# Position terms, last-layer weights and image similarities of a four-layer token tower: work moved between engines, similarities on two row groups

## The edit

Five things change.

- Layer 1 feed-forward: the sum of the first two expert pairs is made by GpSimd instead of VectorE, and two `stay_busy` matmuls stand ahead of the token sums.
- Layer 2 attention: the copies into `pos_bd` stand ahead of the square root `root("x5")` on ScalarE.
- The shift by 4 is made by two scaled copies on ScalarE and a sum on GpSimd, the shift by 2 on GpSimd, and the shift by 1 as two fused operations of VectorE in `shift`.
- The transposes of `w1s` and of the last `w2`, with ScalarE's copies, stand inside layer 2 attention, behind the values' product, in place of half of the 16 `stay_busy` matmuls there.
- Layer 3 attention: `fn` holds the normalized features twice, so that its transpose `ft` fills 128 partitions, and each similarity matmul uses 64 of them, lower and upper in turn (before: 128, of which 64 were zero). The four results of `att @ f` lie in one bank, and VectorE finishes them together.

```diff
 # ScalarE
-            root("x5")
-            table_for(ACT.Exp)
             act.wait_ge(sem("pos_mm"), 1)
             for h in range(HEADS4):
                 ...  # copies into pos_bd
+            root("x5")
+            table_for(ACT.Exp)
             for n, c in enumerate((1, 0)):
                 evac(qk4[:, c, :], bank[3 + c][:, :], "qk2_mm", n + 1, "qk2_ready")
             evac(qk4[:, 2, :], bank[5][:, :], "qk2_mm", 3, "qk2_ready")
+            by_place = bank[0][:, 0:Q * HEADS4 * 2 * SEQ].rearrange("p (b r) -> p b r", r=2 * SEQ)
+            for n, step in enumerate((4, 0)):
+                evac(moved[:, n, :, :], by_place[:, :, step:step + 11], "p2_mm", 1, "p2_parts", ACT.Identity,
+                     scale=bits[:, 1 - n, 0:1])
             evac(v4[:, :, :], tiles(5, P), "qk2_mm", 4, "v2_ready")
+            evac(w1s_t[0:D, 0:NODES], bank[3][0:D, 0:NODES], "w1s_tr", 1, "w1s_ready")
+            evac(w2e_t[:, 0, :], bank[4][:, :], "w2e_tr", 1, "w2e_t_ready")
+            for odd in range(2):
+                ...  # two tails of w2e_t
...
             root("x6")
             table_for(ACT.Gelu)
-            evac(w1s_t[0:D, 0:NODES], bank[3][0:D, 0:NODES], "w1s_tr", 1, "w1s_ready")
-            evac(w2e_t[:, 0, :], bank[5][:, :], "w2e_tr", 1, "w2e_t_ready")
-            for odd in range(2):
-                ...
             evac(xt[6][0:D, :], bank[2][0:D, :], "x6_tr", 1, "x6t_ready")
...
-            evac(ft[0:D, :], bank[2][0:D, :], "f7_tr", 1, "f7t_ready")
+            evac(ft[:, :], bank[2][:, :], "f7_tr", 1, "f7t_ready")

 # GpSimd
+            pool.wait_ge(sem("f1_gated"), 2)
+            pool.tensor_tensor(features1[:, 0, :], features1[:, 0, :], features1[:, 1, :], ALU.add)\
+                .then_inc(sem("f1_first_sum"), 1)
+            centre(hs[4], "x5")
+            pool.wait_ge(sem("p2_parts"), 2)
+            link(pool.tensor_tensor(moved[:, 1, :, :], moved[:, 1, :, :], moved[:, 0, :, :], ALU.add))
+            link(pool.tensor_scalar(moved[:, 0, :, 0:9], moved[:, 1, :, 2:11], bits[:, 1, 1:2], None, ALU.mult))
+            link(pool.tensor_scalar(moved[:, 2, :, 0:9], moved[:, 1, :, 0:9], bits[:, 0, 1:2], None, ALU.mult))
+            pool.tensor_tensor(moved[:, 2, :, 0:9], moved[:, 2, :, 0:9], moved[:, 0, :, 0:9], ALU.add)\
+                .then_inc(sem("posadd_ready"), 1)

 # VectorE
                 if extra is not None:
-                    link(dve.tensor_tensor(c, c, extra, ALU.add))
+                    for n in range(2):
+                        link(dve.scalar_tensor_tensor(out=c, in0=extra[:, :, n:n + SEQ], scalar=bits[:, n, 2:3], in1=c,
+                                                      op0=ALU.mult, op1=ALU.add))
...
             for i in range(NE // 2):
                 gated1(i)
-                if i >= 2:
-                    a_pair, b_pair = (0, 1) if i == 2 else (2, 3)
-                    dve.tensor_tensor(features1[:, a_pair, :], ..., features1[:, b_pair, :], ALU.add)
+            dve.tensor_tensor(features1[:, 2, :], features1[:, 2, :], features1[:, 3, :], ALU.add)
...
-            dve.wait_ge(sem("p2_mm"), 1)
-            for n, (step, to) in enumerate(((4, moved[:, 1, :, :]), (2, moved[:, 2, :, 0:9]), (1, posadd[:, :, :]))):
-                ...  # two operations for each shift
...
-            scaled(fn[:, :, 0:D], 0, "f7", "f7_ready")
+            scaled(fn[:, :, 0:2 * D], 0, "f7", "f7_ready")
             link(dve.tensor_scalar(inner[:, :, :], fn[:, :, 0:D], 0.8, None, ALU.mult))
-            for q in range(Q):
-                dve.wait_ge(sem("sim_av"), q + 1)
-                sim = bank[SIM_BANKS[q]]
-                link(dve.reciprocal(st[:, 0, q:q + 1], sim[:, D:D + 1]))
-                last = dve.scalar_tensor_tensor(out=inner[:, q, :], in0=sim[:, 0:D], scalar=st[:, 0, q:q + 1],
-                                                in1=inner[:, q, :], op0=ALU.mult, op1=ALU.add)
+            dve.wait_ge(sem("sim_av"), 1)
+            sim = tiles(0, D + 1)
+            link(dve.reciprocal(st[:, 0, :], sim[:, :, D]))
+            link(dve.tensor_tensor(sq[:, :, :], sim[:, :, 0:D], bc(st[:, 0, :], 2, D), ALU.mult))
+            link(dve.tensor_tensor(inner[:, :, :], inner[:, :, :], sq[:, :, :], ALU.add))

 # TensorE
+            pe.wait_ge(sem("f1_gated"), 2)
+            stay_busy(1, 2)
             pe.wait_ge(sem("two_i_ready"), 2)
...
+            def heads_turned():
+                ...  # 2 transposes of w1s into bank 3; then, behind p2_parts, 8 of w2 into banks 4 and 0
...
                 if name == "a2":
+                    heads_turned()
+                    pe.wait_ge(sem(values), 1)
+                    stay_busy(5, 8)
+                    pe.wait_ge(sem("w1s_ready"), 1)
+                    pe.wait_ge(sem("w2e_t_ready"), 3)
...
-                last = pe.transpose(bank[3][0:D, c * P:c * P + n], w1s_nat[0:n, c, :], ident[0:n, 0:n])
-            stay_busy(4, 9)
-                    last = pe.transpose(bank[5 + c][0:n, tok(k)], w2e_nat[:, k, h0:h0 + n], ident[:, :])
+            stay_busy(4, 13)
...
             for q in range(Q):
-                pe.matmul(bank[3 + q][:, :], ft[:, tok(q)], ft[:, :], start=True, stop=True)\
+                rows = upper if q % 2 else lower
+                pe.matmul(bank[3 + q][:, :], ft[rows, tok(q)], ft[rows, :], start=True, stop=True)\
                     .then_inc(sem("sim_mm"), 1)
```

More of the change, by code:

```diff
@@ L85, in vit_tower @@
                           "pads_zeroed", "same_lt_ready", "lower8_ready", "pos_bd_zeroed",
-                          "w13_ends_zeroed", "w2e_tails_zeroed", "ft_zeroed"),
+                          "w13_ends_zeroed", "w2e_tails_zeroed"),
             "normed": ("x1_ready", "x2_ready", "x3_ready", "x4_ready", "x4n_ready", "x5n_ready",
@@ L93, in vit_tower @@
             "features_by_dve": ("x5nt_ready", "x8nt_ready", "x9nt_ready"),
+            "marks_by_pool": ("f1_first_sum", "posadd_ready"),
             "marks_by_dve": ("pair_rows_ready", "f1_bias_ready", "r1_gates", "r1_parts", "r1_parts_t", "f1_row_by_dve",
@@ L246, in vit_tower @@
         yacc = sb("yacc", [P, Q, D])
-        posadd = sb("posadd", [P, Q * HEADS4, SEQ])
         pos_bd = sb("pos_bd", [P, HEADS4, 2 * SEQ])
-        fn = sb("fn", [P, Q, D + 1])
+        fn = sb("fn", [P, Q, 2 * D + 1])
         table_probe = sb("table_probe", [1, 32])
@@ L269, in over_experts @@
             over_pairs(eng, step, NE // 2)
-        SIM_BANKS = (0, 1, 2, 7)
         IMG_ORDER = (0, 2, 1, 3)
@@ L420, in _ @@
             pool.memset(pos_bd[:, :, :], 0.0).then_inc(sem("pos_bd_zeroed"), 1)
-            pool.memset(fn[:, :, D:D + 1], 1.0 / (1.0 - 0.8)).then_inc(sem("fn_ones"), 1)
+            pool.memset(fn[:, :, 2 * D:2 * D + 1], 1.0 / (1.0 - 0.8)).then_inc(sem("fn_ones"), 1)
             def centre(src, name):
@@ L435, in _ @@
             pool.memset(w2e_t[:, 1, :], 0.0).then_inc(sem("w2e_tails_zeroed"), 1)
-            pool.memset(ft[:, :], 0.0).then_inc(sem("ft_zeroed"), 1)
-            for n in range(1, 6):
+            for n in range(1, 4):
                 centre(hs[n], f"x{n + 1}")
+            pool.wait_ge(sem("f1_gated"), 2)
[8 more added lines that the diff above has]
+                .then_inc(sem("posadd_ready"), 1)
+            centre(hs[5], "x6")
             for q in range(2):
@@ L616, in _ @@
             evac(qk4[:, 2, :], bank[5][:, :], "qk2_mm", 3, "qk2_ready")
+            by_place = bank[0][:, 0:Q * HEADS4 * 2 * SEQ].rearrange("p (b r) -> p b r", r=2 * SEQ)
+            for n, step in enumerate((4, 0)):
+                evac(moved[:, n, :, :], by_place[:, :, step:step + 11], "p2_mm", 1, "p2_parts", ACT.Identity,
+                     scale=bits[:, 1 - n, 0:1])
             evac(v4[:, :, :], tiles(5, P), "qk2_mm", 4, "v2_ready")
+            evac(w1s_t[0:D, 0:NODES], bank[3][0:D, 0:NODES], "w1s_tr", 1, "w1s_ready")
+            evac(w2e_t[:, 0, :], bank[4][:, :], "w2e_tr", 1, "w2e_t_ready")
+            for odd in range(2):
+                evac(w2e_t[odd * D:odd * D + TAIL, 1, 0:NE // 2 * D].rearrange("p (k c) -> p k c", c=D),
+                     bank[0][0:TAIL, :].rearrange("p (k e c) -> p k e c", e=2, c=D)[:, :, odd, :], "w2e_tr", 2,
+                     "w2e_t_ready")
             def attention4(name):
@@ L630, in _ @@
             table_for(ACT.Gelu)
-            evac(w1s_t[0:D, 0:NODES], bank[3][0:D, 0:NODES], "w1s_tr", 1, "w1s_ready")
-            evac(w2e_t[:, 0, :], bank[5][:, :], "w2e_tr", 1, "w2e_t_ready")
-            for odd in range(2):
-                evac(w2e_t[odd * D:odd * D + TAIL, 1, 0:NE // 2 * D].rearrange("p (k c) -> p k c", c=D),
-                     bank[6][0:TAIL, :].rearrange("p (k e c) -> p k e c", e=2, c=D)[:, :, odd, :], "w2e_tr", 2,
-                     "w2e_t_ready")
             evac(xt[6][0:D, :], bank[2][0:D, :], "x6_tr", 1, "x6t_ready")
@@ L656, in _ @@
             evac(z_t[:, 0, :], bank[0][:, :], "z_tr", CHUNKS, "z_t_ready")
-            act.wait_ge(*nth("ft_zeroed"))
```

(74 more changed lines are left out.)

## The computation

```python
# layer 2 attention: scores with a relative-position term, 4 heads of 16
score = (q + u) @ k.T + shift((q + v) @ pos.T)     # then softmax(score / 4) @ v
# layer 2 ffn: a tree of 255 nodes; node choices are x @ w1s.T, outputs use w2s
# layer 3 attention over all tokens of the image set
f = feats / max(norm(feats), 1e-12)
att = softmax(f @ f.T)                               # 512 x 512
c = 0.8 * f + 0.2 * (att @ f)
out = c / max(norm(c), 1e-12)
# layer 3 ffn: eight experts with w1, w2, w3 (hidden 170), two chosen per token
```

## Where the time went without the edit

| what | value |
|---|---|
| time, median of 3 runs (lowest, highest) | 283.88 us (283.83, 285.57) |
| profiled execution, its own time / its span | 285.75 us / 284.3 us |
| busy: TensorE / VectorE / ScalarE / GpSimd | 92% / 47% / 40% / 7% |
| chain that ended last: TensorE / VectorE / ScalarE | 67% / 21% / 5% |
| mean granted TensorE clock | 0.988 |
| granted clock, in 40 slices | 9 in all but the eighth (49.8 to 56.9 us), which has 5 |
| TensorE's work on the chain from 120.98 to 127.45 us | 6.4 us |

### Its profile

One profiled execution on the slowest core, in us unless ns is written; L12 is line 12 of the kernel. 1 busy time (PEld: TensorE's weight loads), 2 busy tenths in 40 slices (PEclk: granted clock), 3 DMA queues, 4 the chain that ended last, 5 costly groups with the idle time before them and its releaser, 6 DMA issues.

```text
span 284.3 us, 3846 instructions
## 1 busy us (share of the span) xinstructions
PE 261.9 (92%) x1430; PEld 140.0 (49%) x1430; DVE 133.3 (47%) x393; ACT 114.8 (40%) x217; POOL 21.3 (7%) x44
## 2 busy tenths in 40 slices
PE   5998899989999978797889999999999999899995
PEld 1563575447753345375454444444465545553322
DVE  6236737597162471833951111113280767454442
ACT  4256564357569833345621111111046020629400
POOL 8103100000000000000000000000130000003200
PEclk9999995999999999999999999999999999999999
DMA  7924059997000000000000000000000000000000
GB/s 141 196 78 106 10 119 218 200 209 130 2 0 0 1 2 0 0 2 0 0 2 0 0 0 0 0 2 0 0 1 1 2 0 0 2 0 0 0 2 20
DMA packets 31895, 10.30 MB, mean 36 GB/s; under 512 B 30431, under 2 KB 31558, under 8 KB 31878
## 3 DMA queue, kind: packets, MB, share of 16 engines
q1 hardware_dynamic: 31526, 9.59, 19.4%
q10 hardware_dynamic: 352, 0.48, 0.7%
HBM read 9.93 MB, written 0.13 MB: 35 GB/s over the span
## 4 chain that ended last, share of the span: by engine, by line
PE 67%; DVE 21%; ACT 5%; DMA 3%; issue 3%; SPq 0%; DVEq 0%; ACTq 0%
PE bank L1615 19%; PE bank L1223 5%; PE bank L1728 3%; DMA region_a<-in_x_dram 3%; PE bank L1730 3%; PE bank L1481 3%; DVE comp L873 3%; PE bank L1606 2%; PE bank L1263 2%; PE bank L1456 2%; PE bank L1550 2%; DVE wide L903 2%; PE bank L1402 1%; PE bank L1747 1%; PE bank L1679 1%
## 5 line engine op out<-in xcount | busy, mean ns | idle before, releaser
L1223 PE MATMUL bank<-other_b,ident_b 128*128 128x512 bf16 x250 | 64.4, 404 | 5.2 <-POOL other_b L408 3.3
L460 ACT ACTIVATE region_b<-bank 128x512 f32<-128x512 f32 (+3 forms) x53 | 29.3, 572 | 72.1 <-PE bank L1606 48.5
L1615 PE MATMUL bank<-w2s,region_b 128*128 128x512 f32 (+1 forms) x120 | 54.0, 592 | 0.0
L1223 PEld LDWEIGHTS bank<-other_b,ident_b 128*128 128x128 bf16 x250 | 24.7, 104 | 35.1 <-issue 7.9
L1615 PEld LDWEIGHTS bank<-w2s,region_b 128*128 128x128 f32 x120 | 21.6, 190 | 21.5 <-issue 21.5
L1084 DVE TENSOR_TENSOR region_b<-x,upath 128x512 f32<-128x512 f32 x17 | 11.7, 692 | 38.7 <-PE bank L1606 38.3
L472 ACT ACT_TABLE_LOAD x21 | 26.9, 1283 | 1.8 <-PEq L1793 1.4
L460 ACT ACTIVATE region_a<-bank 128x512 f32<-128x512 f32 (+2 forms) x22 | 12.3, 599 | 10.5 <-DVE region_a L1055 2.9
L427 POOL TENSOR_TENSOR xc<-mv,h 128x256 f32<-128x256 f32 x8 | 4.9, 615 | 131.2 <-DVE var L741 127.6
L1606 PEld LDWEIGHTS bank<-ident,region_b 128*128 128x128 f32 x68 | 8.3, 141 | 9.5 <-issue 7.4
L1194 DVE TENSOR_TENSOR region_b<-region_a,bank 128x512 f32<-128x512 f32 (+1 forms) x12 | 7.5, 681 | 10.9 <-PE bank L1728 7.0
(11 more groups left out here) (323 smaller groups left out, 371.0 us busy)
## 6 DMA issues: line engine op xcount, KB each, us to landing
w2s<-in_L_ffn_w2s_dram SPq DMA_DIRECT2D x2, 2032.0 KB, 18.9
region_a<-in_x_dram SPq DMA_DIRECT2D x4, 448.0 KB, 8.8
f_w<-in_L_ffn_W_dram SPq DMA_DIRECT2D x4, 256.0 KB, 5.6
w_nat<-in_L_ffn_w_dram SPq DMA_DIRECT2D x2, 256.0 KB
region_c<-in_L_tok_weight_dram ACTq DMA_DIRECT2D x1, 400.0 KB, 4.6
w2e_nat<-in_L_ffn_w_dram SPq DMA_DIRECT2D x1, 340.0 KB
padded<-in_L_attn_Wv_dram SPq DMA_DIRECT2D x2, 128.0 KB
w_end<-in_L_ffn_w_dram SPq DMA_DIRECT2D x2, 84.0 KB
```

The source lines that it names most:

```text
L460: return act.activation(dst, src, func, **kw).then_inc(sem(done), 1)
L1223: pe.matmul(bank[b][:, :], ident_b[:, :], bc(other_b[:, :], 1, 4), start=True, stop=True)
L1615: last = pe.matmul(bank[4 + q][:, :], z_t[:, s, tok(q)], weights, start=first, stop=final, skip_group_check=True)
```

## Timing with the edit

The edit saved 1.2% of the run time.

| what | before | after |
|---|---|---|
| time, median of 10 runs each (lowest, highest) | 284.58 us (283.72, 287.12) | 281.26 us (280.86, 282.99) |
| ratio after to before | | 0.9882, 95% interval 0.985 to 0.9915 |
| profiled execution, its time / its span | 285.75 / 284.3 us | 281.85 / 279.7 us |
| time outside the span in it | 1.45 us | 2.15 us |
| mean granted TensorE clock in it | 0.988 | 0.985 |

What follows compares the result with a forecast made beforehand. It took chains of waits, not any engine's throughput, to bound the kernel where the change acts. Terms -0.4 - 1.1 - 0.85 - 1.0 - 1.6 = -4.95 us, with 0.25 us allowed for new waits, gave 279.2 us, 277.9 to 281.0.

Steps and rivals of the forecast that it cites:

- first pair sum on GpSimd: Layer 1 feed-forward: VectorE's 0.68 us sum, between two gated results, would run beside them on GpSimd; -0.4 us.
- `pos_bd` ahead of the root: Layer 2 attention: TensorE's transposes would start with their data instead of waiting for the copies into pos_bd; -1.1 us.
- positions on ScalarE and GpSimd: Layer 2 attention: score reductions would no longer wait behind position arithmetic, -1.25 us, second fused operation giving back 0.4; -0.85 us.
- weights' copies away from the tree: Copies of last-layer weights and w1s, 1.23 us directly ahead of the tree's tokens' copy, would leave that path; -1.0 us.
- similarities on two row groups: Layer 3 attention: eight passes on two groups of 64 rows would take 1.92 us instead of 3.70; -1.6 us altogether.
- the step from the chain to the time: Whole kernel: the five chain terms, summing to -4.95 us, were carried to the time with 0.25 us allowed for new waits.
- The extra wait of 0.25 us: Allowance set against the -4.95 us sum for new waits between ScalarE and GpSimd.
- The joint finish: Layer 3 attention: finishing the results together would be shorter than four pairs of operations but start later; -0.1 us.
- The feared fall of the clock: Before the attention's transposes: eight fewer fillers drop TensorE to 1.2 GHz, doubling 6.4 us, to about 285.6 us; slower 0.02.

## Looking back

### Why the prediction was right and where it was wrong

The forecast was 279.2 us, 277.9 to 281.0, from a sum of -4.95 us; measured were 281.26 us, 0.26 us beyond the slow end of the range. The direction was right, and the kernel is faster because the chain of waits between 97 and 224 us became shorter by 4.37 us: at four places the next step waits less, and the eight similarity passes take less time. That is the main cause, and each part was measured in the trace of a run of its own:

| part | forecast | measured | by the run |
|---|---|---|---|
| first pair sum on GpSimd | -0.4 us | -0.34 us | pair sum alone, 5.66 to 5.32 us |
| `pos_bd` ahead of the root | -1.1 us | -1.11 us | that alone, 5.08 to 3.97 us |
| positions on ScalarE and GpSimd | -0.85 us | -0.78 us | the changed kernel with them put back, 11.09 to 11.87 us |
| weights' copies away from the tree | -1.0 us | -0.97 us | that alone, 4.86 to 3.89 us |
| similarities on two row groups | -1.6 us | -1.13 us | that alone, 15.59 to 14.45 us |

Their sum is -4.33 us, beside the 4.37 us of the full change: the parts add up. Two steps of the prediction failed, the size of the similarities' term and the step from the chain to the time.

- **Four of five terms** were right within 0.1 us. They were read in the same way: what ends last ahead of the next step, and when its other input was ready. For the pair sum the size was right and the reason was not: TensorE's token sums and the two added matmuls were to bound the stage, but in the changed kernel TensorE waits 0.50 us for GpSimd's sum. The extra wait of 0.25 us allowed between ScalarE and GpSimd in the position terms did not come: GpSimd had its result at 114.95 us, 0.19 us before VectorE took it.
- **The similarities' term was mis-sized**, -1.13 us for -1.6. It was added up from -1.8 us for the passes, +0.3 us for writing `fn` twice and -0.1 us for the joint finish. The passes themselves fell from 3.70 to 1.99 us, close to the 1.92 us read from another stage. But the stage doesn't end there. Passes and products together fell by 1.52 us only (6.95 to 5.43). The doubled `fn` cost 0.29 us, as forecast. The joint finish took 0.1 us more where 0.1 us less was forecast: before, VectorE finished the first tiles while TensorE still made the last products, and with all results in one bank it starts when the last is done.
- **The step from the chain to the time was missing.** The sum was subtracted from the time as if nothing outside the span could change. The changed kernel has 2.1 us of its time outside the span, before has 1.5 us (14 and 75 executions). This gives back 0.6 us, so that 3.7 us of gain reach the time at equal clock. The similarities, the pair sum, the weights' move, the order of the copies and two more semaphores showed 1.5 to 1.6 us each when alone. With the positions put back on VectorE and the rest kept it was 1.9 us. The positions' move alone was not run. No part that ran alone brings it, and its cause is not settled.
- **The base was a favourable one.** The sum was taken from 283.88 us, the median of three runs. In 23 executions with a granted clock of 0.996 or more the kernel before takes 283.65 us, and in 28 with 0.984 to 0.988 it takes 285.48. The three runs carry no clock of their own, but two of them, 283.83 and 283.88, lie where the first group lies. The changed kernel had only 1 of 14 executions in that group, at 279.98 us, and most at 0.990 to 0.994, at 280.94 us. So about 1 us of the miss goes with the clock, and some of it is luck: before's median over ten runs was itself 284.58 us. Whether the change has a share in it is open. In the changed kernel and the three other programs that have the weights' transposes moved and eight fillers fewer, 3 of 42 executions reached 0.996; in before and the four programs without that move it was 31 of 108. With a gain on the chain that is 0.3 us smaller than the sum less the allowance (4.37 against 4.70), 0.6 us outside the span, and 1.0 us for the clock, 279.2 becomes 281.1.
- **The feared fall of the clock** was the strongest way to slower, with the 6.4 us of TensorE's work behind it doubled. Ahead of the attention's transposes it showed in one profile, with the weights' move alone: after 2.95 us of idle TensorE the granted clock was 0.57 for 4 us. It cost 1.0 us and ate the microsecond that the move gained (284.74 us, ratio 1.0014). In the changed kernel the faster positions cut that idle time to 2.16 us, and both its profiles kept the full clock there. That the shorter idle time is the reason is not shown, as the changed kernel with the positions put back on VectorE kept the full clock after 2.94 us of idle time too.

The pair sum went against a rule: "GPSIMD Engine Reference" in the Trainium skill, section "4.1 Engine selection", sends sums of two inputs to VectorE, and says that GpSimd takes about twice as long. The trace agrees: 1.27 us against 0.68 for the same sum. The slower engine still wins 0.34 us here, as it works beside VectorE's gated results, although its sum is now what TensorE waits for.

### What to carry to other kernels

Price each moved operation by the wait that it ends on the chain, not by its length: four of the five prices came out within 0.1 us, and the five measured gains add up to that of the whole within 0.05 us. For a stage made faster on TensorE, carry the sum on to the next engine's start, as an overlap at its end (tiles finished one by one) can be what the faster form gives up. And before a chain's sum is subtracted from a time, compare executions of equal granted clock, and look at the time outside the span: here these two were worth about 1.0 and 0.6 us, more than any error of the sum. Count also how many executions of each program reach the full clock, as a comparison at equal clock can't show a change that moves them.

### What the runs showed of the hardware

- The same program, over 75 executions, took 283.3 to 287.7 us, and longer with a lower mean granted clock: 283.65 us at 0.996 or more, 287.28 at 0.979 to 0.982. In a profile the low clock (0.50) came at 43 to 49 us, with TensorE busy for 12.05 of the 13 us before; a program with the same 12.05 us kept 1.00 there. It moved between executions: one of the changed kernel had it at 62 to 66 us instead, and two other programs had none in their profiles.
- The time outside the span differs between programs and is constant to 0.1 us or so over the executions of one: 1.5 us in six programs of this study, and 1.9, 2.1 and 2.2 in three. Two more semaphores did not lengthen it, nor did any of the four parts that ran alone.
- Matmuls of 64 rows, alternating between the lower and upper half, ran eight passes in 1.99 us where 128 rows took 3.70, in float32 with 512 columns.
